# Dilated attention stage: scores from two-head products in 64x64 tiles, and the high half of y taken earlier on ScalarE

## The chip, the cores and the metric

The kernel runs on one core of a Trainium2 chip. The metric is the device time of one execution in microseconds (us), given as the median of several runs of the same program. Beside those runs one further execution was taken with the hardware profiler; its rows are the ones quoted below.

## The reference, cut to what matters

The model has three parts in a row: a dilated attention over tokens, a windowed causal attention, and a routed feed-forward layer. Only the first is touched here. It takes every second token of each 128-token segment, so that a segment holds 64 queries and 64 keys, projects them to q, k and v with 16 heads of 32 numbers, and attends inside the segment, in fp32:

```python
xs = x.reshape(B, -1, SEGMENT_SIZE, D)[:, :, ::DILATION, :]
qkv = jnp.einsum('bnld,ed->bnle', xs, Wqkv) + b_qkv
scores = jnp.einsum('bnqhd,bnkhd->bnhqk', q, k) * scale     # per segment n
attn = jax.nn.softmax(scores, axis=-1)
out = jnp.einsum('bnhqk,bnkhd->bnqhd', attn, v).reshape(B, N, L, D)
out = jnp.einsum('bnld,ed->bnle', out, Wout) + b_out
```

There are 4096 selected tokens of 512 numbers, 64 segments of 64 tokens.

## The kernel before, in words

The whole program is three stages in turn, `dilated_attention`, `causal_attention` and `routed_experts`; each is written per engine as one in-order instruction stream, with semaphores between the engines. The order on every engine is written out by hand in functions called `iteration`.

The dilated stage works on pairs: a pair is two tiles of 128 tokens (index `a` is 0 or 1), so four segments of 64 tokens (`s` is the segment in a tile), and there are 16 pairs (`p` is 0 to 15). It is pipelined over two pairs: in one iteration TensorE does the front of pair p and the back of pair p-1. Its order in the steady loop is

- `project_qk(p)` (L379): q and k transposed, 96 products of 256 columns in fp32r, into PSUM banks 0 to 3; bank i may be overwritten once `exp_done` says that the exponentials of pair p-1 in it are done;
- `transpose_probs(p-1, 0)` (L402), `project_v(p, 0)` (L391), `weigh_values(p-1, 0)` (L424), `project_v(p, 1)`, `transpose_probs(p-1, 1)`;
- `scores(p, 0)` and `scores(p, 1)` (L413), into banks 0 and 1 for tile 0 and banks 2 and 3 for tile 1;
- `weigh_values(p-1, 1)` (L424), into bank 5;
- `project_out(p-1, 0)` and `project_out(p-1, 1)` (L436), which wait for `y_lo_done`, the low half of y in the same tile, and for `v_taken`.

For the scores the keys of a segment lie in `k_blk` as a block diagonal: for each group of 128 feature rows (`ft` is 0 to 3) there are four heads of 32 rows, and four column blocks of 64 keys, of which a head's rows hold its own keys and zeros elsewhere (the zeros are written once, by GpSimd, L158). One product takes q of one segment as stationary (128 rows, 64 columns) and 256 columns of `k_blk` as moving data. The two segments of a tile go to the two halves of the output partitions, so each product uses a tile of the array of 128 rows by 64 columns. A tile needs 8 such products; an fp32 product shows as two records in the profile. `s_full` is raised after the first bank (4 products) and after the second.

VectorE (`iteration`, in order): scale the probabilities of pair p-1, take the transposed ones, `take_v(p, 0)` (L304), `y_low(p-1, 0)` (L321), then `maxima(p, 0)` and `maxima(p, 1)` (L327, four reductions, one for each bank, each behind `s_full`), `take_v(p, 1)` (waits for `weigh_values(p-1, 1)`), `y_low(p-1, 1)`, and the two `take_out` (L335).

ScalarE: `take_qk(p)` (L230 q, L239 k into `k_blk`, 16 instructions of 32 partitions), `y_high(p-1, 0)` (L253), `exps(p, 0)` (L247: 16 exponentials, 8 for each bank, each behind `max_done`), `y_high(p-1, 1)`, `exps(p, 1)`.

y is split in a high half (rounded to fp32r, ScalarE, `y_high`) and a low half (the rest, VectorE, `y_low`, behind `y_hi_done`), since `project_out` is made of fp32r products of both.

GpSimd splits the next x (L164, L166, behind `v_full`), adds a bias to the finished tile (`add_bo`, L174, behind `h1_done`), and splits and stores two chunks of expert weights in each iteration (L177 to L190, 32 chunks in all; four of them are left for the end of the stage). SyncE loads x and stores the results.

Of the kernel before, what the change touches and what calls it, by code (L numbers as in the profile page):

```python
# [6 lines left out]
ACT, ALU, AX = mybir.ActivationFunctionType, mybir.AluOpType, mybir.AxisListType  # L7

P = 128
D = 512  # L10
KT = D // P
NH, HD = 16, 32
NG = 4
SEG = 64
T = 32 * P
NTILE = T // P
PAIR = 2 * P
# [15 lines left out]
def dilated_attention(nc, x_pairs, wqkv, bqk, bv, wout, bout, bo_sb, h1_dram, h1b_dram, h1_stored, h1_out, next_h1, wa_parts, ident, early_loads, wb, wb_parts,  # L33
# [9 lines left out]
    with ctx:  # L43
        sb = lambda name, shape, dt=F32: ctx.enter_context(nc.sbuf_tensor("a_" + name, shape, dt))
        sem = lambda name: ctx.enter_context(nc.semaphore("a_" + name))
        bank = [ctx.enter_context(nc.psum_tensor(f"a_bank{i}", [P, 512], F32)) for i in range(8)]
# [10 lines left out]
        x_hi = sb("x_hi", [P, KT, PAIR], F32R)  # L57
        x_lo = sb("x_lo", [P, KT, PAIR], F32R)
        q_T = sb("q_T", [P, KT, PAIR])
        k_blk = sb("k_blk", [P, 4, KT, 4, SEG])  # L60
        v_blk = [sb(f"v_blk{a}", [P, 2, 8, 64]) for a in range(2)]
        neg_max = [sb(f"neg_max{a}", [P, NH]) for a in range(2)]
        probs = [sb(f"probs{a}", [P, NH, SEG]) for a in range(2)]
        probs_T = sb("probs_T", [P, 8, P])
        sums = [sb(f"sums{a}", [P, NH]) for a in range(2)]
# [16 lines left out]
        s_full, max_done, exp_done = sem("s_full"), sem("max_done"), sem("exp_done")  # L82
# [3 lines left out]
        out_full, h1_done = sem("out_full"), sem("h1_done")  # L86
        next_h1_in = sem("next_h1_in")

        pool_held = sem("pool_held")
        h1b_done, h1b_stored = sem("h1b_done"), [sem(f"h1b_stored{a}") for a in range(2)]  # L90
        chunk_in, chunk_hi_done, chunk_lo_done, chunk_stored = sem("chunk_in"), sem("chunk_hi_done"), sem("chunk_lo_done"), sem("chunk_stored")

# [124 lines left out]
        @block.scalar  # L217
        def _(act):
            for c in range(5):
                act.wait_ge(w_in[c], 16)  # L220
                nc.scalar.copy(his[c], stage[c]).then_inc(w_hi_done, 1)
            act.wait_ge(scaled_bias, 1)
            act.wait_ge(zeroed, 3)

            def take_qk(p):

                for i in range(2):
                    act.wait_ge(qk_full, 4 * p + i + 1)
                    for ft in (2 * i, 2 * i + 1):
                        last = nc.scalar.activation(q_T[:, ft, :], bank[i][:, (ft % 2) * PAIR:(ft % 2 + 1) * PAIR],  # L230
                                                    ACT.Identity, bias=bqk_sb[:, ft:ft + 1], scale=SCALE)
                    last.then_inc(q_taken, 1)
                for i in range(2):
                    act.wait_ge(qk_full, 4 * p + i + 3)
                    for ft in (2 * i, 2 * i + 1):
                        for h in range(4):
                            r = slice(HD * h, HD * h + HD)
                            src = bank[2 + i][r, (ft % 2) * PAIR:(ft % 2 + 1) * PAIR]
                            last = nc.scalar.activation(k_blk[r, :, ft, h, :], src.rearrange("p (s k) -> p s k", s=4),  # L239
                                                        ACT.Identity, bias=bqk_sb[r, 4 + ft:5 + ft])  # L240
                    last.then_inc(k_taken, 1)

            def exps(p, a):
                for i in range(2):
                    act.wait_ge(max_done, 4 * p + 2 * a + i + 1)
                    for h in range(8 * i, 8 * i + 8):
                        last = nc.scalar.activation(probs[a][:, h, :], bank[2 * a + i][:, (h % 8) * SEG:(h % 8 + 1) * SEG],  # L247
                                                    ACT.Exp, bias=neg_max[a][:, h:h + 1], accum_out=sums[a][:, h:h + 1])
                    last.then_inc(exp_done, 1)

            def y_high(p, a):
                act.wait_ge(pv_full, 2 * p + a + 1)
                nc.scalar.copy(y_hi[a][:].rearrange("p k t -> p (k t)"), bank[5][:]).then_inc(y_hi_done, 1)  # L253

            def iteration(p, new, old):
                if new:
                    take_qk(p)
                if old:
                    y_high(p - 1, 0)
                if new:  # L260
                    exps(p, 0)
                if old:
                    y_high(p - 1, 1)
                if new:
                    exps(p, 1)

            iteration(0, True, False)
            with act.Fori(1, NPAIR) as p:
                iteration(p, True, True)
            iteration(NPAIR, False, True)  # L270

        @block.vector
# [92 lines left out]
        def _(pe):  # L365
# [40 lines left out]
            def scores(p, a):  # L406
                pe.wait_ge(q_taken, 2 * (p + 1))
                pe.wait_ge(k_taken, 2 * (p + 1))
                for i in range(2):
                    for ft in (2 * i, 2 * i + 1):  # L410
                        for s in range(2):
                            c = (ft % 2) * PAIR
                            last = nc.tensor.matmul(bank[2 * a + i][64 * s:64 * s + 64, c:c + PAIR],  # L413
                                                    q_T[:, ft, a * P + s * SEG:a * P + (s + 1) * SEG],
                                                    k_blk[:, 2 * a + s, ft, :, :].rearrange("p h k -> p (h k)"), start=True, stop=True)
                    last.then_inc(s_full, 1)

            def weigh_values(p, a):
                pe.wait_ge(pT_taken, 4 * p + 2 * a + 2)
                pe.wait_ge(v_taken, 2 * p + a + 1)  # L420
                for hp in range(8):
                    for s in range(2):
                        r, c = hp % 2, (hp // 2) * P + s * SEG
                        last = nc.tensor.matmul(bank[5][64 * r:64 * r + 64, c:c + SEG], v_blk[a][:, s, hp, :],  # L424
                                                probs_T[:, hp, s * SEG:(s + 1) * SEG], start=True, stop=True)
                last.then_inc(pv_full, 1)

            def project_out(p, a, new):
# [11 lines left out]
            def iteration(p, new, old, first_old=False):  # L440
                if new:
                    project_qk(p, not old)
                if old:
                    transpose_probs(p - 1, 0, first_old)
                if new:
                    project_v(p, 0, not old)
                if old:
                    weigh_values(p - 1, 0)
                if new:
                    project_v(p, 1, not old)  # L450
                if old:
                    transpose_probs(p - 1, 1, first_old)
                if new:
                    scores(p, 0)
                    scores(p, 1)
                if old:
                    weigh_values(p - 1, 1)
                    project_out(p - 1, 0, new)
                    project_out(p - 1, 1, new)
# [939 lines left out]
def build(nc, a, out):  # L1399
# [10 lines left out]
    with ExitStack() as ctx:  # L1410
# [27 lines left out]
        with nc.sbuf_tensor("chunk_lo", [P, D], F32R) as chunk_lo:  # L1438
            dilated_attention(nc, a["x_pairs"], a["wqkv"], a["bqk"], a["bv"], a["wout"], a["bout"], small["bo"], h1_dram, h1b_dram, h1_stored, h1_out, next_h1,
                              wa_parts, small["ident"], loads(SMALL), (a["wq"], a["wkv"], a["wo"]), wb_parts, a["w12"], chunk_parts + (chunk_lo[:],), halves_dram)  # L1440
# [53 lines left out]
```

## Time and profile before

| | us |
|---|---|
| median of 3 runs (lowest, highest) | 1530.68 (1528.19, 1533.86) |
| profiled execution, its own time | 1524.62 |
| its span, first to last instruction | 1523.1 |
| busy: TensorE products | 1392.8 (91%) |
| busy: TensorE weight loads | 1080.5 (71%) |
| busy: VectorE | 814.6 (53%) |
| busy: ScalarE | 777.1 (51%) |
| busy: GpSimd | 615.2 (40%) |
| scores of the dilated stage (L413), 512 records | 58.8 |

The profiled execution's own time is 1.5 us above its span, and 0.4% below the median of the runs. Lines are those of the kernel before. In the rows PE is TensorE's products, PEld its weight loads, DVE VectorE, ACT ScalarE, POOL GpSimd. A product's row gives the tile of the array that it uses as rows*columns (`128*64`) and its moving data (`128x256`). Records of products overlap in the pipeline, so what one costs is read from the starts, not from its length.

### The profile page before, as it was taken

The numbers are of one execution on the slowest core, as the hardware profiler recorded it, in microseconds if no ns is written. First come the engines' busy times: TensorE is split into PE (matmuls) and PEld (weight loads), VectorE is DVE, ScalarE is ACT, GpSimd is POOL, SyncE is SP. The second block draws the span as 40 slices with busy tenths as digits, with TensorE's granted clock in tenths as the row PEclk, the third lists the DMA queues.
The fourth block names the chain that finished last, engine by engine and source line by source line (L and its number), as shares of the span: only waits on it lengthen the run. The fifth ranks groups of instructions, "written<-read, shape, count | busy, mean of one in ns | idle before, by whom it ended". The sixth has DMA issues, their size and how long they took to land. (4 is left out here: it accounts for less than half of the span.)

```text
span 1523.1 us, 31019 instructions
## 1 busy us (share of the span) xinstructions
PE 1392.8 (91%) x9617; PEld 1080.5 (71%) x9650; DVE 814.6 (53%) x1574; ACT 777.1 (51%) x2986; POOL 615.2 (40%) x736
## 2 busy tenths in 40 slices
PE   7999999999999459999999999994389999999995
PEld 6888888888888347787778787773356666666663
DVE  5455544554455347777777777764533333333332
ACT  6665756576666137776767777771122222222221
POOL 2244454445446512322323232322635555555553
PEclk9999999999999779999999999996599999999998
DMA  7132232323332341212121212216885455555553
GB/s 262 63 104 83 90 124 100 100 83 112 116 103 76 132 144 56 76 62 76 62 77 61 83 61 77 71 54 179 189 203 94 95 97 97 94 88 96 94 91 61
DMA packets 73099, 151.69 MB, mean 100 GB/s; under 512 B 13424, under 2 KB 15088, under 8 KB 72688
## 3 DMA queue, kind: packets, MB, share of 16 engines
q0 software_dynamic: 32256, 79.78, 22.2%
q1 hardware_dynamic: 40816, 71.56, 14.2%
q8 instruction: 16, 0.26, 0.1%
q14 instruction: 11, 0.09, 0.0%
HBM read 81.81 MB, written 69.50 MB: 99 GB/s over the span
## 5 line engine op out<-in xcount | busy, mean ns | idle before, releaser
L653 ACT ACTIVATE b_probs<-b_bank,b_neg_max 128x128 f32<-128x128 f32 x512 | 179.8, 407 | 60.9 <-DVE b_neg_max L754 60.9
L247 ACT ACTIVATE a_probs<-a_bank,a_neg_max 128x64 f32<-128x64 f32 x512 | 154.1, 413 | 77.0 <-DVE a_neg_max L327 77.0
L1326 PE MATMUL d_bank<-halves,d_xg_T_hi 128*128 x576 | 188.2, 408 | 2.3 <-DVE d_xg_T_lo L1250 2.3
L1150 POOL DMA_INDIRECT out<-d_y,d_idx_out x72 | 116.0, 1612 | 139.3 <-DMA out<-d_y,d_idx_out 96.6
L580 POOL TENSOR_TENSOR b_rstd<-b_var,b_minus_half 128x1 f32<-128x1 f32 x64 | 35.2, 550 | 322.9 <-DVE b_var L713 320.1
L379 PE MATMUL a_bank<-a_x_hi,wqkv_hi 128*128 128x256 f32 x512 | 145.4, 284 | 11.0 <-DVE wqkv_lo L286 10.2
L1342 PE MATMUL d_bank<-weights_arena,d_hidden_T 128*128 x288 | 143.1, 620 | 7.8 <-issue 5.3
L379 PE MATMUL a_bank<-a_x_lo,wqkv_hi 128*128 128x256 f32 x512 | 145.1, 283 | 0.0
L379 PE MATMUL a_bank<-a_x_hi,wqkv_lo 128*128 128x256 f32 x512 | 145.0, 283 | 0.0
L247 ACT ACTIVATION_READ_ACCUMULATOR a_probs<-a_bank,a_neg_max 128x1 f32 x512 | 138.9, 306 | 0.0
L239 ACT ACTIVATE a_k_blk<-a_bank,a_bqk_sb 32x256 f32<-32x256 f32 x256 | 119.5, 467 | 31.5 <-PE a_bank L379 28.3
L1254 DVE TENSOR_TENSOR d_hidden<-d_gate,d_bank 128x256 f32<-128x256 f32 x72 | 30.3, 421 | 188.8 <-ACT d_gate L1092 188.8
L653 ACT ACTIVATION_READ_ACCUMULATOR b_probs<-b_bank,b_neg_max 128x1 f32 x512 | 126.0, 246 | 0.0
L1326 PEld LDWEIGHTS d_bank<-halves,d_xg_T_hi 128*128 128x128 f32 x576 | 103.9, 190 | 24.6 <-issue 4.8
L1092 ACT ACTIVATE d_gate<-d_bank 128x256 f32<-128x256 f32 x72 | 27.7, 384 | 179.8 <-PE d_bank L1326 179.8
L292 DVE COPY a_probs_T<-a_bank 128x512 f32<-128x512 f32 x64 | 41.4, 687 | 144.4 <-PE a_bank L402 144.3
L1326 PE MATMUL d_bank<-halves,d_xg_T_lo 128*128 x288 | 114.3, 397 | 0.0
L379 PEld LDWEIGHTS a_bank<-a_x_hi,wqkv_hi 128*128 128x128 f32 x512 | 97.8, 191 | 11.6 <-issue 11.0
L379 PEld LDWEIGHTS a_bank<-a_x_lo,wqkv_hi 128*128 128x128 f32 x512 | 97.9, 191 | 0.6
L1141 POOL DMA_INDIRECT d_xg<-xn_dram,d_idx_in x72 | 73.3, 1017 | 62.0 <-POOL d_idx_in L1138 59.9
L379 PEld LDWEIGHTS a_bank<-a_x_hi,wqkv_lo 128*128 128x128 f32 x512 | 97.8, 191 | 0.0
L174 POOL TENSOR_TENSOR a_h1b<-h_out,small_bo 128x512 f32<-128x512 f32 x32 | 49.1, 1537 | 114.0 <-DVE h_out L335 113.9
(198 smaller groups left out, 3562.3 us busy)
## 6 DMA issues: line engine op xcount, KB each, us to landing
halves<-halves_dram POOLq DMA_DIRECT2D x16, 1024.0 KB, 13.5
a_x_raw<-x_pairs SPq DMA_DIRECT2D x16, 512.0 KB, 4.1
weights_arena<-w POOLq DMA_DIRECT2D x32, 256.0 KB, 3.3
h_dram<-h_out SPq DMA_DIRECT2D x32, 256.0 KB, 2.0
h1b_dram<-a_h1b SPq DMA_DIRECT2D x32, 256.0 KB, 4.1
halves_dram<-chunk_hi POOLq DMA_DIRECT2D x32, 256.0 KB, 2.3
halves_dram<-chunk_lo POOLq DMA_DIRECT2D x32, 256.0 KB, 2.9
next_h<-h_dram SPq DMA_DIRECT2D x32, 256.0 KB, 2.8
```

What stands on the lines that cost most here:

```text
L174: pool.tensor_tensor(h1b[a][:], h1[a][:], bo_sb[:], ALU.add).then_inc(h1b_done, 1)
L239: last = nc.scalar.activation(k_blk[r, :, ft, h, :], src.rearrange("p (s k) -> p s k", s=4), ACT.Identity, bias=bqk_sb[r, 4 + ft:5 + ft])
L247: last = nc.scalar.activation(probs[a][:, h, :], bank[2 * a + i][:, (h % 8) * SEG:(h % 8 + 1) * SEG], ACT.Exp, bias=neg_max[a][:, h:h + 1] ...
L292: nc.vector.tensor_copy(probs_T[:, 4 * i:4 * i + 4, :].rearrange("p h q -> p (h q)"), bank[4 + i][:]).then_inc(pT_taken, 1)
L379: last = nc.tensor.matmul(dst, w[:, kt, e:e + P], x[:, kt, :], start=n == 0, stop=n == 3 * KT - 1)
L580: pool.tensor_tensor(out[:], var[:], minus_half[:], ALU.pow).then_inc(done, 1)
L653: last = nc.scalar.activation(probs[:, g, j, :], bank[g][:, j * P:(j + 1) * P], ACT.Exp, bias=neg_max[:, h:h + 1], accum_out=sums[:, h:h + 1])
L1141: pool.indirect_dma_start(xg[slot][:], None, xn_dram, bass.IndirectOffsetOnAxis(idx_in[slot][:, 0:1], 0)).then_inc(xg_in[slot], 16)
L1150: pool.indirect_dma_start(out_dram, bass.IndirectOffsetOnAxis(idx_out[par][:, 0:1], 0), y[par][:], None, compute_op=ALU.add).then_inc(adde ...
L1254: V.tensor_tensor(hidden[par][:], gate[par][:], bank[2 + par][:, PAIR:2 * PAIR], ALU.mult).then_inc(hidden_done, 1)
L1326: last = nc.tensor.matmul(bank[2 + par][:], x[:, kt], w, start=n == 0, stop=n == 3 * KT - 1)
L1342: last = nc.tensor.matmul(bank[6 + par][:], hidden_T[:, ft], w3[:, bass.ds(e * EXP3 + ft * D, D)], start=ft == 0, stop=ft == 1)
```

## The change

Four edits. `k_blk` is half as wide: two column blocks of 64 keys instead of four, head h of a group going to block h % 2. The scores of a tile become 16 products instead of 8: for each `ft`, segment `s` and half `i` of the 128 rows (two heads), with 64 rows and 64 columns of q as stationary and 128 columns of `k_blk` as moving data; the half `i` chooses the bank, so both banks of a tile are finished at the end, and `s_full` is raised twice there. A `sem_inc` stands on TensorE's stream ahead of them. As a bank now holds heads 4 ft + 2 i and 4 ft + 2 i + 1, `weigh_values` picks the transposed probabilities in another order (same products, same sizes). On ScalarE `exps` is done a bank at a time, and `y_high(p-1, 1)` stands after the first bank of tile 0 instead of after the second.

```diff
-        k_blk = sb("k_blk", [P, 4, KT, 4, SEG])
+        k_blk = sb("k_blk", [P, 4, KT, 2, SEG])
...
-        pool_held = sem("pool_held")
+        pool_held, pe_held = sem("pool_held"), sem("pe_held")
...
-                            last = nc.scalar.activation(k_blk[r, :, ft, h, :], src.rearrange("p (s k) -> p s k", s=4),
+                            last = nc.scalar.activation(k_blk[r, :, ft, h % 2, :], src.rearrange("p (s k) -> p s k", s=4),
...
                 if new:
-                    exps(p, 0)
+                    exps(p, 0, 0)
                 if old:
                     y_high(p - 1, 1)
                 if new:
-                    exps(p, 1)
+                    exps(p, 0, 1)
+                    exps(p, 1, 0)
+                    exps(p, 1, 1)
...
             def scores(p, a):
                 pe.wait_ge(q_taken, 2 * (p + 1))
                 pe.wait_ge(k_taken, 2 * (p + 1))
-                for i in range(2):
-                    for ft in (2 * i, 2 * i + 1):
-                        for s in range(2):
-                            c = (ft % 2) * PAIR
-                            last = nc.tensor.matmul(bank[2 * a + i][64 * s:64 * s + 64, c:c + PAIR],
-                                                    q_T[:, ft, a * P + s * SEG:a * P + (s + 1) * SEG],
-                                                    k_blk[:, 2 * a + s, ft, :, :].rearrange("p h k -> p (h k)"), start=True, stop=True)
-                    last.then_inc(s_full, 1)
+                pe.sem_inc(pe_held, 1)
+                for ft in range(KT):
+                    for s in range(2):
+                        for i in range(2):
+                            r = slice(64 * i, 64 * i + 64)
+                            last = nc.tensor.matmul(bank[2 * a + i][64 * s:64 * s + 64, ft * P:(ft + 1) * P],
+                                                    q_T[r, ft, a * P + s * SEG:a * P + (s + 1) * SEG],
+                                                    k_blk[r, 2 * a + s, ft, :, :].rearrange("p h k -> p (h k)"), start=True, stop=True)
+                            if ft == KT - 1 and s == 1:
+                                last.then_inc(s_full, 1)
...
-                for hp in range(8):
-                    for s in range(2):
-                        r, c = hp % 2, (hp // 2) * P + s * SEG
-                        last = nc.tensor.matmul(bank[5][64 * r:64 * r + 64, c:c + SEG], v_blk[a][:, s, hp, :],
-                                                probs_T[:, hp, s * SEG:(s + 1) * SEG], start=True, stop=True)
+                for ft in range(KT):
+                    for r in range(2):
+                        for s in range(2):
+                            c = ft * P + s * SEG
+                            last = nc.tensor.matmul(bank[5][64 * r:64 * r + 64, c:c + SEG], v_blk[a][:, s, 2 * ft + r, :],
+                                                    probs_T[:, 4 * r + ft, s * SEG:(s + 1) * SEG], start=True, stop=True)
```

## Rows read from the trace of the kernel before

**Rows 1.** Busy time by stretch: the middle of the dilated stage (columns named first).

```profile
core 0: us, PE busy (x) PEld busy (x) DVE busy (x) ACT busy (x) POOL busy (x), PEclk, DMA share, GB/s
55.00:500.00 445.00, 438.13 (x3672) 376.58 (x3668) 223.97 (x405) 287.00 (x1268) 206.63 (x201) 1.00 0.30 99
```

**Rows 2.** Timeline of PE, pair 8: start us, length us, line, count, [idle before, releaser].

```profile
297.71 1.20 PE L424 MATMUL a_bank<-a_probs_T,a_v_blk 128*64 128x64 f32 x32
298.84 0.50 PE L391 MATMUL a_bank<-wqkv_hi,a_x_hi 128*128 128x512 f32 x1
...
302.71 3.67 PE L413 MATMUL a_bank<-a_k_blk,a_q_T 128*64 128x256 f32 x32
306.21 1.15 PE L424 MATMUL a_bank<-a_probs_T,a_v_blk 128*64 128x64 f32 x32
307.29 0.50 PE L436 MATMUL a_bank<-a_wo_hi,a_y_hi 128*128 128x512 f32 x1
...
309.70 0.39 PE L436 MATMUL a_bank<-a_wo_lo,a_y_hi 128*128 128x512 f32 x1
309.93 0.39 PE L436 MATMUL a_bank<-a_wo_hi,a_y_lo 128*128 128x512 f32 x1
310.76 0.47 PE L436 MATMUL a_bank<-a_wo_hi,a_y_hi 128*128 128x512 f32 x1 [0.44 <-DVE a_y_lo L321]
```

**Rows 3.** Timeline of PE, the scores of the next pair.

```profile
333.69 3.67 PE L413 MATMUL a_bank<-a_k_blk,a_q_T 128*64 128x256 f32 x32
```

**Rows 4.** Timeline of DVE, the same iteration as rows 2.

```profile
298.95 1.73 DVE L304 TENSOR_TENSOR a_v_blk<-a_bank,a_bv_sb 64x256 f32<-64x256 f32 x4 [1.39 <-PE a_bank L424]
300.71 0.69 DVE L321 TENSOR_TENSOR a_y_lo<-a_bank,a_y_hi 128x512 fp32r<-128x512 f32 x1
...
303.84 0.69 DVE L327 TENSOR_REDUCE a_neg_max<-a_bank 128x8 f32<-128x512 f32 x1 [0.17 <-PE a_bank L413]
...
307.47 1.73 DVE L304 TENSOR_TENSOR a_v_blk<-a_bank,a_bv_sb 64x256 f32<-64x256 f32 x4 [0.35 <-PE a_bank L424]
309.92 0.69 DVE L321 TENSOR_TENSOR a_y_lo<-a_bank,a_y_hi 128x512 fp32r<-128x512 f32 x1 [0.72 <-ACT a_y_hi L253]
310.55 0.69 DVE L335 TENSOR_TENSOR h_out<-a_bank,a_bout_sb 128x512 f32<-128x512 f32 x1
```

**Rows 5.** Timeline of ACT, the same iteration.

```profile
304.56 0.32 ACT L247 ACTIVATE a_probs<-a_bank,a_neg_max 128x64 f32<-128x64 f32 x1 [4.96 <-DVE a_neg_max L327]
...
306.89 0.36 ACT L247 ACTIVATE a_probs<-a_bank,a_neg_max 128x64 f32<-128x64 f32 x1
...
309.21 0.68 ACT L253 CAST a_y_hi<-a_bank 128x512 fp32r<-128x512 f32 x1
...
314.03 0.53 ACT L247 ACTIVATE a_probs<-a_bank,a_neg_max 128x64 f32<-128x64 f32 x1
...
316.62 0.84 ACT L230 ACTIVATE a_q_T<-a_bank,a_bqk_sb 128x256 f32<-128x256 f32 x2 [1.98 <-PE a_bank L379]
```

**Rows 6.** Timeline of PE cut at 303.00: the first two pairs of rows 2's scores.

```profile
302.71 0.65 PE L413 MATMUL a_bank<-a_k_blk,a_q_T 128*64 128x256 f32 x4
```

**Rows 7.** Timeline of PE, scores of the causal stage, cut at 722.05, 722.25, 722.47, whole.

```profile
721.99 0.39 PE L885 MATMUL b_bank<-b_kT,b_qT 32*128 32x128 f32 x4
...
721.99 0.50 PE L885 MATMUL b_bank<-b_kT,b_qT 32*128 32x128 f32 x8
...
721.99 0.73 PE L885 MATMUL b_bank<-b_kT,b_qT 32*128 32x128 f32 x16
...
721.99 1.17 PE L885 MATMUL b_bank<-b_kT,b_qT 32*128 32x128 f32 x32
723.09 0.50 PE L840 MATMUL b_bank<-wq_hi,b_xT_hi 128*128 128x512 f32 x1
```

**Rows 8.** Timeline of PE, the end of pair 0's scores.

```profile
34.55 0.36 PE L379 MATMUL a_bank<-a_x_hi,wqkv_hi 128*128 128x256 f32 x1 [0.81 <-ACT a_probs L247]
```

**Rows 9.** Timeline of POOL, an iteration and the end of the stage.

```profile
302.16 1.04 POOL L164 CAST a_x_hi<-a_x_raw 128x1024 fp32r<-128x1024 f32 x1 [4.53 <-PE a_bank L391]
...
497.78 1.31 POOL L174 TENSOR_TENSOR a_h1b<-h_out,small_bo 128x512 f32<-128x512 f32 x1 [4.07 <-DVE h_out L335]
...
528.32 2.49 POOL L174 TENSOR_TENSOR a_h1b<-h_out,small_bo 128x512 f32<-128x512 f32 x2
```

More of the change, by code:

```diff
@@ L238, in take_qk, with exps @@
                             src = bank[2 + i][r, (ft % 2) * PAIR:(ft % 2 + 1) * PAIR]
-                            last = nc.scalar.activation(k_blk[r, :, ft, h, :], src.rearrange("p (s k) -> p s k", s=4),
+                            last = nc.scalar.activation(k_blk[r, :, ft, h % 2, :], src.rearrange("p (s k) -> p s k", s=4),
                                                         ACT.Identity, bias=bqk_sb[r, 4 + ft:5 + ft])
                     last.then_inc(k_taken, 1)
-            def exps(p, a):
-                for i in range(2):
[L245 to L249, printed above, removed]
+            def exps(p, a, i):
+                act.wait_ge(max_done, 4 * p + 2 * a + i + 1)
+                for h in range(8 * i, 8 * i + 8):
+                    last = nc.scalar.activation(probs[a][:, h, :], bank[2 * a + i][:, (h % 8) * SEG:(h % 8 + 1) * SEG],
+                                                ACT.Exp, bias=neg_max[a][:, h:h + 1], accum_out=sums[a][:, h:h + 1])
+                last.then_inc(exp_done, 1)
             def y_high(p, a):
@@ L408, in scores @@
                 pe.wait_ge(k_taken, 2 * (p + 1))
-                for i in range(2):
-                    for ft in (2 * i, 2 * i + 1):
-                        for s in range(2):
-                            c = (ft % 2) * PAIR
-                            last = nc.tensor.matmul(bank[2 * a + i][64 * s:64 * s + 64, c:c + PAIR],
-                                                    q_T[:, ft, a * P + s * SEG:a * P + (s + 1) * SEG],
-                                                    k_blk[:, 2 * a + s, ft, :, :].rearrange("p h k -> p (h k)"), start=True, stop=True)
-                    last.then_inc(s_full, 1)
+                pe.sem_inc(pe_held, 1)
[8 more added lines that the diff above has]
+                                last.then_inc(s_full, 1)
             def weigh_values(p, a):
```

## The prediction

> **What bounds the kernel now.** I read the busy time by stretch first: in the middle of the dilated stage TensorE's products are busy 438.13 of 445.00 us at the full granted clock (1.00, which is 2.4 GHz), ScalarE 287 and VectorE 224 [rows 1]. So the stage is as long as TensorE's stream, and what counts is each product's place in it. The timeline of PE then gives one iteration: from one pair's scores to the next pair's, 302.71 to 333.69, is 30.98 us [rows 2, 3], and the only pause in it worth naming is ahead of the second output projection, which starts at 310.76 behind VectorE's y_lo [rows 2]. The first projection's last product starts at 309.93, 0.23 after the one before it, so the second could have started at 310.16: 0.60 us are lost there. The timelines of DVE and ACT say why: y_lo (309.92) waits for y_hi, which ScalarE takes at 309.21, after 16 exponentials that began at 304.56 [rows 4, 5]. Weigh_values had its result two microseconds earlier.
>
> I count from the start of the scores, S = 302.71. Today the second projection starts at S + 8.05.
>
> **The scores.** Today 32 records take 306.21 - 302.71 = 3.50 us [rows 2]. Four records reach 0.65 us from the start and 32 reach 3.67 [rows 2, 6], so each further pair costs 3.02 / 14 = 0.216 us: the two column tiles run side by side, 256 columns each. After the change there are 64 records of 128 columns in four tiles. No row shows 64x64 tiles. The nearest is the causal stage, whose scores are fp32 products of the same 128 columns in four row tiles: 8, 16 and 32 records reach 0.50, 0.73 and 1.17 us, so each further four records cost 0.67 / 6 = 0.112 us, and the whole burst takes 723.09 - 721.99 = 1.10, that is 8 x 0.112 and 0.20 more for its start and the change of tile shape behind it [rows 7]. Half of the pair's 0.216 gives the same step (0.108), so I take sixteen groups of four: 16 x 0.112 + 0.20 = 1.99 us. Ends: two tiles at a time, 32 x 0.112 + 0.20 = 3.78; no overlap at all, 64 x 0.112 + 0.20 = 7.37; and below, 16 x 0.108 with no extra, 1.73.
>
> The Trainium skill (TensorE: Matmul & The Clock Gate, Measured speedup vs the span model) gives four row tiles 3.07 times the speed of one, not four times. By that the 7.17 us of records in turn would become an estimated 2.33, and the forecast below some 3.5 us later. The trace has 32 x 0.112 / 1.10 = 3.25 times for the whole short burst [rows 7], so it agrees about a burst, and the difference is the 0.20 that I count once for a burst twice as long.
>
> **Weigh_values behind them** now follows another tile shape. The same 32 records take 1.08 us behind the scores and 1.13 behind a 128x128 projection (306.21 to 307.29, 297.71 to 298.84) [rows 2]; I take 1.13. Its new order has the same products, so nothing else. It ends at S + 3.12 (today S + 4.58), and the first projection (2.87, from 307.29 to 310.16) at S + 5.99. The added sem_inc is unseen in the rows: between 0 and two further burst starts of 0.20. I take 0, since TensorE turns out to have 0.32 us to spare below.
>
> **y_high.** If only the scores changed, the gain would be lost: y_hi would still be taken after 16 exponentials, and the second projection would start where it does now. The move puts it after 8. The first maximum starts at S + 1.13 today; the last group of tile 0 would start at 0.08 + 7 x 0.112 (taking 0.08 of the 0.20 at the front), a record lasts 0.27 (1.17 less the last group's start), and 0.05 is the gap today between a record's end and the reduction, so S + 1.19: both banks come together, but as late as the first comes now. ScalarE starts 0.72 after that (303.84 to 304.56), takes 8 exponentials in 2.33 (304.56 to 306.89) [rows 4, 5] and reaches y_high at S + 4.24. Its new wait is for weigh_values, whose result is there by about S + 3.3 (its end, and 0.18 as between 307.29 and 307.47), so it holds nothing up; behind it stand 24 exponentials, which would all be late if the products came later than S + 4.24. y_hi is usable 0.71 on (309.21 to 309.92), S + 4.95. No DMA moves with it.
>
> What is late next is VectorE: four reductions at 0.63 each (y_lo to the next instruction, 309.92 to 310.55), since the second tile's scores no longer arrive after them, then take_v, 1.76 until y_lo may start (298.95 to 300.71) [rows 4]. That is S + 1.19 + 2.52 + 1.76 = S + 5.47 for y_lo, and the projection follows 0.84 later, as 309.92 to 310.76 [rows 2, 4]: S + 6.31. TensorE is ready at S + 5.99, so 0.32 of waiting stays.
>
> **The sum.** 8.05 - 6.31 = 1.74 us for each iteration that has scores and a back half: pairs 1 to 15, so 26.1. Pair 0 gains nothing: there project_qk waits for the first exponentials already (0.81 us idle) [rows 8], and they come 0.06 later. I write 26. Bounds: with VectorE quicker than I think, TensorE's own 8.05 - 5.99 = 2.06, 30.9 us; with the four tiles at 0.136 a step (weigh_values' 32 records in 1.08, times four [rows 2]), the first maximum comes 0.16 later and the gain is 1.58, 23.7 us.
>
> What hides the rest: ScalarE's last exponential starts at 314.03 and its next work at 316.62 after a 1.98 us wait [rows 5]; that wait shrinks to about 0.2, and is followed by others. GpSimd waits 4.53 us in each iteration for a product of TensorE and 4.07 at the last one [rows 9]; the first is set inside TensorE's unchanged part, the second shrinks to 2.3. Its tail of four chunks until 528.32 starts with the last tiles and moves with them. The zeroing of k_blk is halved, at the very start beside the loads.
>
> The profiled execution took 1524.62 us, so by it 1498.6. It lies 0.4% below the median of the runs, 1530.68, against which the result will stand: **1504.7 us**. A difference of 0.5% (7.7 us) is about what can be told from none.
>
> **Rivals.**
> Row halves in turn (slight gain). If two tiles of one column half can't run together, groups of two cost 0.112: scores 3.66 to 3.78, TensorE ready at about S + 7.7, y_lo in time. The gain is the shortened wait alone, 0.3 to 0.4 us, some 5 us in all: 1526. For it: no row has row and column tiles at once. Against: each alone overlaps fully [rows 6, 7].
> No overlap in 64x64 tiles (slower). Then the scores take 7.37 and the second projection starts at S + 11.37: 3.3 us later, fifteen times, and about 3 for pair 0: 53 us, 1584. It decides from scores of 4.05 us on (8.05 less 2.87 and 1.13), 16 steps of 0.24. Against it are the same rows.
> The gain is given back at the stage's end. If GpSimd's chunks set the end whatever TensorE does, the time stays at 1530. Against: it waits for TensorE in each iteration [rows 9].
>
> **How the numbers follow.** Forecast, with both paces of the four tiles, 0.80; row halves in turn 0.10; no overlap 0.06; given back 0.04. The forecast alone is faster by over 0.5%: 0.80; the first and third rivals lie within it: 0.14; slower 0.06. Range: 30.9 us gained from the profiled execution's own time is 1494; 23.7 from the median is 1507, 3 more for the runs' spread and 5 for a VectorE chain that is 0.3 us an iteration longer is 1515. The rivals, 2 in 10, lie outside.
>
> **What would show it.** L413 with 1024 records on 64*64 tiles, four starting together, about 2.0 us from the first to weigh_values; 29.2 us from scores to scores; y_high after 8 exponentials with no wait; the second projection still waiting 0.3 us for y_lo. Wrong would be: starts in twos or singly, or a wait of ScalarE for weigh_values, or a longer GpSimd tail behind the last projection.

## The result and the profile after

The changed kernel takes **1504.01 us** (median of four runs, 1502.42 to 1505.04) against 1531.69 for the kernel before, of which a fourth run was taken beside it (1528.19 to 1533.86). The ratio is 0.9827, 95% interval 0.9814 to 0.9839. The profiled execution of after took 1504.12 us, so it stands for the median; that of before lies 7 us under its own. Those 7 us lie behind the dilated stage: from the first product of the causal stage to the end of the span, before's execution spent 981.2 us, after's 988.2, and the experiments' below 984 to 990. So what the change did is read up to that product, which starts at 541.91 before and at 514.38 after: 27.5 us earlier, as the medians say (27.7).

The page of after begins with the span and the busy times by engine:

```profile
span 1502.6 us, 32075 instructions
...
PE 1374.6 (91%) x10161; PEld 1074.2 (71%) x10162; DVE 809.6 (54%) x1574; ACT 775.6 (52%) x2986; POOL 612.3 (41%) x736
```

Before, PE was busy 1392.8 us in 9617 records, so there are 544 more records and 18 us less. Of the records, 16 x 32 = 512 are the scores'; the other 32 are mask products of the causal stage, of which the trace of before has 96 and that of after 128, so they are missing in the first and not new in the second.

Now the iteration that answers to [rows 2 to 5]. First PE: the scores, weigh_values, the first product of the first projection, its last, the first of the second, and the next scores.

```profile
258.86 1.98 PE L415 MATMUL a_bank<-a_k_blk,a_q_T 64*64 64x128 f32 x64
260.76 1.20 PE L428 MATMUL a_bank<-a_probs_T,a_v_blk 128*64 128x64 f32 x32
261.89 0.50 PE L440 MATMUL a_bank<-a_wo_hi,a_y_hi 128*128 128x512 f32 x1
...
264.54 0.39 PE L440 MATMUL a_bank<-a_wo_hi,a_y_lo 128*128 128x512 f32 x1
265.00 0.47 PE L440 MATMUL a_bank<-a_wo_hi,a_y_hi 128*128 128x512 f32 x1
...
287.94 1.98 PE L415 MATMUL a_bank<-a_k_blk,a_q_T 64*64 64x128 f32 x64
```

Times are counted from the start of the scores, S = 258.86. Weigh_values starts at S + 1.90 (3.50 before), the first projection at S + 3.03 (4.58), the second at S + 6.14 (8.05). Scores to scores is 29.08 us, where it was 30.98. One gap is left: 264.54 to 265.00 is 0.46, and between two products of a projection that run without a wait it is 0.23.

DVE and ACT in the same iteration (ACT: the first exponential, y_high, the exponential behind it, and the next pair's q_T):

```profile
260.01 2.48 DVE L328 TENSOR_REDUCE a_neg_max<-a_bank 128x8 f32<-128x512 f32 x4 [0.20 <-PE a_bank L415]
262.41 1.72 DVE L305 TENSOR_TENSOR a_v_blk<-a_bank,a_bv_sb 64x256 f32<-64x256 f32 x4
264.17 0.69 DVE L322 TENSOR_TENSOR a_y_lo<-a_bank,a_y_hi 128x512 fp32r<-128x512 f32 x1
```

```profile
260.74 0.31 ACT L246 ACTIVATE a_probs<-a_bank,a_neg_max 128x64 f32<-128x64 f32 x1 [5.00 <-DVE a_neg_max L328]
...
263.06 0.62 ACT L252 CAST a_y_hi<-a_bank 128x512 fp32r<-128x512 f32 x1
263.53 0.37 ACT L246 ACTIVATE a_probs<-a_bank,a_neg_max 128x64 f32<-128x64 f32 x1
...
270.88 0.84 ACT L230 ACTIVATE a_q_T<-a_bank,a_bqk_sb 128x256 f32<-128x256 f32 x2
```

y_high stands at S + 4.20 with no wait in brackets, and y_lo follows VectorE's own take_v without one (before, it waited 0.72 us for y_hi [rows 4]). So the second projection now seems to be late by VectorE's own row of work (four maxima, take_v, y_lo); the experiments below test that. ScalarE's 1.98 us wait ahead of q_T [rows 5] is gone.

Pair 0 has no second projection, and there something else shows. PE, the scores of pair 0 and the product behind them, which answers to [rows 8]:

```profile
29.01 1.98 PE L415 MATMUL a_bank<-a_k_blk,a_q_T 64*64 64x128 f32 x64
33.50 0.36 PE L380 MATMUL a_bank<-a_x_hi,wqkv_hi 128*128 128x256 f32 x1 [2.52 <-ACT a_probs L246]
```

And stretches of after: length, busy time and count of PE, PEld, DVE, ACT and POOL, then the granted clock (1.00 is 2.4 GHz, 0.50 is 1.2), DMA share, GB/s.

```profile
33.50:34.70 1.20, 1.20 (x10) 1.20 (x11) 1.11 (x5) 1.20 (x11) 0.00 (x0) 1.00 0.72 212
34.70:38.10 3.40, 3.40 (x18) 3.40 (x18) 1.56 (x3) 3.40 (x26) 0.00 (x0) 0.50 0.43 161
55.00:470.00 415.00, 413.86 (x4149) 367.48 (x4148) 219.45 (x404) 282.52 (x1241) 205.42 (x200) 1.00 0.32 106
```

The exponentials that project_qk waits for come no sooner than before, so the faster scores turned 0.81 us of idling into 2.52. Behind it TensorE's clock is at the lower level for 3.4 us. From pair 0's scores to pair 1's it takes 26.22 us, where it took 24.69: 1.53 us lost. In the middle of the stage TensorE is busy 413.86 of 415 us, at the full clock.

### The profile page after: what moved, and what is told of

It is laid out like the page before. It is cut to its first block and busy times, and to the rows that moved or that the text cites. A ratio compares the mean times of both kernels' runs of the same rounds, so it can differ in the third digit from the quotient of the medians.

```text
span 1502.6 us, 32075 instructions
## 1 busy us (share of the span) xinstructions
PE 1374.6 (91%) x10161; PEld 1074.2 (71%) x10162; DVE 809.6 (54%) x1574; ACT 775.6 (52%) x2986; POOL 612.3 (41%) x736
## 5 line engine op out<-in xcount | busy, mean ns | idle before, releaser
L380 PE MATMUL a_bank<-a_x_hi,wqkv_hi 128*128 128x256 f32 x512 | 145.7, 285 | 12.5 <-DVE wqkv_lo L287 10.0
L1258 DVE TENSOR_TENSOR d_hidden<-d_gate,d_bank 128x256 f32<-128x256 f32 x72 | 30.3, 421 | 188.6 <-ACT d_gate L1096 188.6
L664 ACT COPY b_probs_T<-b_bank 128x512 f32<-128x512 f32 x128 | 66.1, 603 | 52.3 <-PE b_bank L897 52.3
```

What stands on the lines that cost most here:

```text
L380: last = nc.tensor.matmul(dst, w[:, kt, e:e + P], x[:, kt, :], start=n == 0, stop=n == 3 * KT - 1)
L664: nc.scalar.copy(probs_T[:, g, :], bank[g][:]).then_inc(pT_taken, 1)
L1258: V.tensor_tensor(hidden[par][:], gate[par][:], bank[2 + par][:, PAIR:2 * PAIR], ALU.mult).then_inc(hidden_done, 1)
```

## The experiments

The theory: the two parts carry one gain between them. The tiles free TensorE 1.6 us an iteration, and only the earlier y_high lets the second projection use them, until VectorE's y_lo sets it. Rivals: the tiles alone bring it; ScalarE still sets the second projection; the tiles overlap only when issued in turn over all four. Ratios are to the kernel before, run on the same chip beside them: 1531.5 us for the tiles alone, the move alone, the row halves in turn and y_high behind 12, and 1530.5 for the rest.

**The tiles alone**: y_high goes back behind all 16 exponentials.

```diff
                 if new:
                     exps(p, 0, 0)
+                    exps(p, 0, 1)
                 if old:
                     y_high(p - 1, 1)
                 if new:
-                    exps(p, 0, 1)
```

> The changed kernel with y_high put back behind sixteen exponentials. Theory A (each iteration is paced by the start of the second output projection, which waits for the later of TensorE and y_lo): scores still take 1.9 us, y_hi comes at about 7.2 us after the scores' start (1.88 + 16 x 0.29 + 0.71), the second projection starts at about 8.1 us as before the change and waits some 2 us for it; no gain, 1531 to 1534 us (pair 0 loses 1.5 as in the changed kernel). Rival (the two edits add up, TensorE's shorter scores are gained by themselves): 15 x 1.5 = 23 us, 1508 us.

Measured: 1536.8 us, 1.004 (1.0027 to 1.0053), so 0.4% slower than before. PE, DVE and ACT in one iteration, whose scores start at 274.52:

```profile
280.20 0.39 PE L440 MATMUL a_bank<-a_wo_hi,a_y_lo 128*128 128x512 f32 x1
282.59 0.47 PE L440 MATMUL a_bank<-a_wo_hi,a_y_hi 128*128 128x512 f32 x1 [2.00 <-DVE a_y_lo L322]
```

```profile
281.75 0.69 DVE L322 TENSOR_TENSOR a_y_lo<-a_bank,a_y_hi 128x512 fp32r<-128x512 f32 x1 [1.95 <-ACT a_y_hi L252]
```

```profile
281.05 0.67 ACT L252 CAST a_y_hi<-a_bank 128x512 fp32r<-128x512 f32 x1
```

The second projection starts at S + 8.07, where it was before: the faster scores have only made the wait longer, 2.00 us where it was 0.44, and scores to scores is 31.00 as before. So the tiles alone bring nothing. Pair 0 does not lose the 1.5 us that the expectation had for it: its pause is 2.52 us here too, but the clock stays up, and pair 0's scores to pair 1's are 24.68 us. Why slower: in three of the fifteen iterations the clock falls right behind the wait for y_lo, and these take 32.6 us, 3 x 1.6 = 4.8 together. One of them, the stretch with the wait (the second projection starts at 62.39) and the next, in the columns used above for after:

```profile
59.00:63.30 4.30, 2.31 (x11) 1.60 (x10) 1.89 (x4) 4.30 (x29) 0.18 (x1) 1.00 0.00 0
63.30:66.70 3.40, 3.40 (x10) 2.62 (x9) 0.00 (x0) 2.96 (x21) 1.11 (x1) 0.50 0.23 82
```

**The move alone**: the kernel before, with its old tiles, and y_high behind 8 exponentials (`exps` takes the bank as an argument, as in the changed kernel).

```diff
...
                 if new:
-                    exps(p, 0)
+                    exps(p, 0, 0)
                 if old:
                     y_high(p - 1, 1)
                 if new:
-                    exps(p, 1)
+                    exps(p, 0, 1)
+                    exps(p, 1, 0)
+                    exps(p, 1, 1)
```

> The kernel before with only y_high moved behind eight exponentials. Theory A: the wait of 0.60 us ahead of the second projection goes, nothing else: 15 x 0.6 = 9 us, 1522 to 1523 us, and TensorE has no wait there. Rival (edits add up): what the tiles do not give, some 4 us, 1527 us. Second rival (ScalarE now waits for weigh_values in front of 24 exponentials, and gives it back): no change, 1531 us.

Measured: 1519.4 us, 0.9935 (0.9909 to 0.9961). The end of the first projection and the start of the second on PE, and y_high on ACT:

```profile
274.22 0.39 PE L437 MATMUL a_bank<-a_wo_hi,a_y_lo 128*128 128x512 f32 x1
274.45 0.39 PE L437 MATMUL a_bank<-a_wo_hi,a_y_hi 128*128 128x512 f32 x1
```

```profile
302.01 0.59 ACT L252 CAST a_y_hi<-a_bank 128x512 fp32r<-128x512 f32 x1 [0.35 <-PE a_bank L425]
```

The projections follow each other at 0.23, with no wait. Scores to scores is 30.32, 0.67 less than before, of which 0.60 is the wait itself; a first product behind a wait also takes 0.47 where the others take 0.39, and those 0.08 go with it. ScalarE now does wait for weigh_values, 0.35 us, as the old scores are slow, and it costs nothing. So each part alone gives 0 and 0.67 an iteration, and both together 1.91: most of the gain, 1.24 of the 1.91, comes only when both are there.

**Row halves in turn**: for each tile of 128 tokens all products of one half of the rows (two heads of each four), then all of the other, with `s_full` raised after each half.

```diff
-                for ft in range(KT):
-                    for s in range(2):
-                        for i in range(2):
+                for i in range(2):
+                    for ft in range(KT):
+                        for s in range(2):
...
-                            if ft == KT - 1 and s == 1:
-                                last.then_inc(s_full, 1)
+                    last.then_inc(s_full, 1)
```

> The changed kernel with the loops turned round: all products of the upper row half of a tile, then all of the lower half, with s_full after each. Theory A (the gain is that row halves run side by side, and the array takes products in the order in which they are issued): two tiles at a time, scores 3.6 to 3.8 us, about 1526 us. Rival 1 (it is the narrower moving data, not the overlap of row halves): 1.9 us, 1504 us. Rival 2 (each tile of the array has a queue of its own, so the lower half starts as soon as it is issued): between 2 and 3 us, 1505 to 1515 us.

Measured: 1508.1 us, 0.9865 (0.9835 to 0.9896); the scores take 2.52 us. PE's scores in this kernel, with the view ended at 260.50, 260.90, 261.50, and whole; then in after, ended at 258.90 and 259.30 (the count is of the records that had started by then):

```profile
260.43 0.33 PE L415 MATMUL a_bank<-a_k_blk,a_q_T 64*64 64x128 f32 x2
...
260.43 0.65 PE L415 MATMUL a_bank<-a_k_blk,a_q_T 64*64 64x128 f32 x8
...
260.43 1.33 PE L415 MATMUL a_bank<-a_k_blk,a_q_T 64*64 64x128 f32 x28
...
260.43 2.59 PE L415 MATMUL a_bank<-a_k_blk,a_q_T 64*64 64x128 f32 x64
```

```profile
258.86 0.34 PE L415 MATMUL a_bank<-a_k_blk,a_q_T 64*64 64x128 f32 x4
...
258.86 0.67 PE L415 MATMUL a_bank<-a_k_blk,a_q_T 64*64 64x128 f32 x16
```

In after four records start at once, and 16 within 0.44 us, as the changed loops issue them. Here two start, eight have started after 0.47 us, and then it goes faster: 28 after 1.07, where twos at 0.112 would give 19 or 20. Only 16 records belong to the first half, in two tiles of the array. By their pace the starts fall into four rows of eight pairs, one row for each half; they begin 0, 0.50, 1.00 and 1.50 us after the first start, and a row lasts 0.82 us from its first start to its last. So when the second half begins, three pairs of the first are still to start: the array takes a product of a free tile ahead of one that was issued sooner and waits. This is the expectation's second rival (2 to 3 us, 1505 to 1515), and its theory of two tiles at a time is refuted. The Trainium skill (TensorEngine Tiling (Array Packing), Key Properties) says that tiles work independently of each other. That agrees with these counts. The Trainium skill (TensorE: Matmul & The Clock Gate, Part 3: Packing small matmuls — row/col tiling) has matmuls start strictly in the order of issue. On that these counts speak otherwise.

**y_high behind 12** exponentials, and **behind 5**, in the changed kernel: does ScalarE still set the second projection? (`exps` is given the range of heads of a bank that it takes.)

```diff
...
                     exps(p, 0, 0)
+                    exps(p, 0, 1, range(0, 4))
                 if old:
                     y_high(p - 1, 1)
                 if new:
-                    exps(p, 0, 1)
+                    exps(p, 0, 1, range(4, 8))
```

> The changed kernel with y_high behind twelve exponentials instead of eight. Theory A: y_hi four exponentials (1.16 us) later, so y_lo starts at about 6.1 us after the scores' start instead of 5.3 and the second projection at 6.9 instead of 6.1: 15 x 0.77 = 11.6 us slower than the changed kernel, 1515 to 1516 us. Rival (y_hi is no longer what the projection waits for in any position): 1504 us.

```diff
...
-                    exps(p, 0, 0)
+                    exps(p, 0, 0, range(0, 5))
                 if old:
                     y_high(p - 1, 1)
                 if new:
+                    exps(p, 0, 0, range(5, 8))
                     exps(p, 0, 1)
```

> The changed kernel with y_high behind five exponentials instead of eight. Theory A: VectorE, not ScalarE, is what the second projection still waits for, so an earlier y_hi changes nothing: 1504 us, y_lo at the same 5.3 us after the scores' start. Rival (y_hi still sets it): 0.23 us for each iteration, 3.4 us, 1500 to 1501 us.

Measured: 1515.5 us, 0.9901 (0.9880 to 0.9922), behind 12, and 1504.7, 0.9830 (0.9815 to 0.9845), behind 5. PE and DVE with y_high behind 12, scores at 263.91:

```profile
270.79 0.47 PE L443 MATMUL a_bank<-a_wo_hi,a_y_hi 128*128 128x512 f32 x1 [0.81 <-DVE a_y_lo L325]
```

```profile
269.95 0.69 DVE L325 TENSOR_TENSOR a_y_lo<-a_bank,a_y_hi 128x512 fp32r<-128x512 f32 x1 [0.77 <-ACT a_y_hi L254]
```

Now y_lo waits for ScalarE again, the projection starts at S + 6.88, 0.74 later than in after, and an iteration takes 29.83. Behind 5, y_high comes 0.9 us sooner and nothing follows from it: the second projection starts at S + 6.14 as in after, and an iteration takes 29.10. At 8 it is VectorE that is last.

**The fourth maximum behind y_low**: VectorE takes three maxima, take_v and y_lo, then the last maximum, whose exponentials come only after 24 others.

```diff
...
-                    maxima(p, 0)
-                    maxima(p, 1)
+                    maxima(p, 0, 0)
+                    maxima(p, 0, 1)
+                    maxima(p, 1, 0)
                 if old:
                     take_v(p, 1)
                     y_low(p - 1, 1)
+                if new:
+                    maxima(p, 1, 1)
```

> The changed kernel with the fourth reduction on VectorE put behind y_low of the pair before. Theory A (what is left of the wait ahead of the second projection is VectorE's four reductions and take_v in front of y_low): y_lo 0.5 us earlier, the wait of 0.23 us goes, 15 x 0.23 = 3.4 us, 1500 to 1501 us. Rival (ScalarE's y_hi or TensorE itself sets it now): no change, 1504 us.

Measured: 1500.5 us, 0.9806 (0.9793 to 0.9820). DVE, and the two projections on PE, with scores at 285.15:

```profile
286.31 1.89 DVE L327 TENSOR_REDUCE a_neg_max<-a_bank 128x8 f32<-128x512 f32 x3 [0.20 <-PE a_bank L417]
288.36 1.73 DVE L305 TENSOR_TENSOR a_v_blk<-a_bank,a_bv_sb 64x256 f32<-64x256 f32 x4 [0.17 <-PE a_bank L430]
290.12 0.69 DVE L322 TENSOR_TENSOR a_y_lo<-a_bank,a_y_hi 128x512 fp32r<-128x512 f32 x1
```

```profile
290.83 0.39 PE L442 MATMUL a_bank<-a_wo_hi,a_y_lo 128*128 128x512 f32 x1
291.06 0.40 PE L442 MATMUL a_bank<-a_wo_hi,a_y_hi 128*128 128x512 f32 x1
```

The last wait is gone (0.23 between the projections), and an iteration takes 28.77, 0.32 less than after: some 0.24 of wait and 0.08 of a slow first product.

**Filling the pause of pair 0**: ten products of 512 columns behind the first scores, into a bank that later products overwrite; their result is not used.

```diff
+                if new and not old:
+                    for n in range(10):
+                        nc.tensor.matmul(bank[5][:], w_hi[:, 0, 0:P], w_hi[:, 0, 2 * D:3 * D], start=True, stop=True)
```

> The changed kernel with ten more products (512 columns each, into a bank that nobody reads at that time) behind the scores of pair 0, where TensorE idles 2.5 us. They add nothing to the result. Theory A (that pause lets the granted clock fall to 1.2 GHz for the products behind it): the clock stays at 2.4 GHz there, the 96 projection products of pair 1 take 11.4 us instead of 12.9, the stage is 1.5 us shorter, 1502.5 us. Rival (the fall of the clock does not hang on the pause): 12.9 us again, 1504 us.

Measured: 1502.8 us, 0.9815 (0.9800 to 0.9830). PE in pair 0, then the stretch that answers to after's slow one:

```profile
28.72 1.98 PE L415 MATMUL a_bank<-a_k_blk,a_q_T 64*64 64x128 f32 x64
30.62 2.56 PE L462 MATMUL a_bank<-wqkv_hi 128*128 128x512 f32 x10
33.22 0.36 PE L380 MATMUL a_bank<-a_x_hi,wqkv_hi 128*128 128x256 f32 x1
```

```profile
34.50:37.90 3.40, 3.40 (x31) 3.40 (x30) 1.47 (x3) 3.40 (x26) 0.00 (x0) 1.00 0.43 161
```

31 records in 3.4 us at the full clock, where after has 18. Pair 0's scores to pair 1's are 24.69 us again, as before the change. The time itself moves by less than the interval; the 1.53 us are read from the profile. One profile each: the clock fell behind the open pause in five of six kernels, and in neither of the two whose pause is filled. So the pause matters, but does not bring the fall each time.

**Both**, the late maximum and the filled pause:

> The changed kernel with both: the fourth reduction behind y_low, and the pause of pair 0 filled with ten products whose result is not used. Theory A: 3.4 + 1.5 = 4.9 us, 1499 us. Rivals: one of the two alone, 1500.6 or 1502.5 us.

Measured: 1499.24 us (1497.17 to 1502.11), 0.9796 (0.9783 to 0.9810), the lowest of all; its interval lies just below that of after, and overlaps that of the late maximum alone. Pair 0 takes 24.69 and an iteration 28.77.

## Why the prediction came out, point by point

The time hit (1504.7 forecast, 1504.01 measured). Its largest term, the gain of an iteration, rests on a mechanism that the experiments bear out; that it hit to 0.7 us is luck, as errors of 1 to 2 us cancelled (under "The sum").

**The scores**: 1.91 us against 1.99. In after a group of four starts every 0.109 us, so sixteen are 1.75, and the start and the change of tile shape cost 0.16 and not the 0.20 taken from the short causal burst. The Trainium skill's factor of 3.07 (TensorE: Matmul & The Clock Gate, Measured speedup vs the span model), by which the estimate was 2.33, doesn't hold for this burst: 64 records in turn at 0.112, a time that no run shows, would be 7.17 us, 3.75 times the measured 1.91.

**Weigh_values** at 1.13, **y_high** at S + 4.20 (4.24 forecast) and no wait of ScalarE: as said.

**VectorE as the next limit**: right in kind, which the 12 and the 5 exponentials and the late maximum show, and 0.17 too long: the first maximum at S + 1.15 (1.19), four maxima in 2.40 (2.52), take_v's 1.76 and the step to TensorE as forecast. So the second projection starts at S + 6.14 (6.31), 0.23 us of wait are left (0.32), and an iteration gains 1.91, not 1.74.

**Pair 0 is the step that failed.** The prediction said that it gains nothing, had its exponentials 0.06 later and took the rest as unchanged. The product behind the pause does come at the same place (33.50 - 29.01 = 4.49; before 34.55 - 30.07 = 4.48), but the longer pause was costed at nothing, and the clock at half speed behind it cost 1.53 us. With the pause filled these are not lost.

**The sum.** Fifteen iterations at 1.91 would be 28.6. In the profiled executions the fourteen from pair 1's scores to pair 15's give 14 x 1.905 = 26.7, where 14 x 1.74 = 24.4 were forecast. From pair 15's scores to the stage's last product only 0.7 is gained, not 1.74: the half-clock stretch in that tail is 13.7 us long in after and 10.2 in before. The tail takes 30.3 us in before, 29.6 in after, and 28.3 with the pause of pair 0 filled, where the stretch is 10.2 long as in before. Both lengths stand among the experiments, whatever their edit. Pair 0 costs 1.5. Against that its scores start 1.1 us sooner, at 29.01 and not 30.07, which the prediction didn't have. It had the halved zeroing of k_blk hidden, beside the loads. The first projection on PE shows where the 1.1 us come from; before, then after:

```profile
10.18 0.55 PE L379 MATMUL a_bank<-a_x_hi,wqkv_hi 128*128 128x256 f32 x1 [10.18 <-DVE wqkv_lo L286]
...
16.08 0.41 PE L379 MATMUL a_bank<-a_x_hi,wqkv_hi 128*128 128x256 f32 x1
16.30 0.32 PE L379 MATMUL a_bank<-a_x_lo,wqkv_hi 128*128 128x256 f32 x1
16.45 0.28 PE L379 MATMUL a_bank<-a_x_hi,wqkv_lo 128*128 128x256 f32 x1
```

```profile
10.00 0.55 PE L380 MATMUL a_bank<-a_x_hi,wqkv_hi 128*128 128x256 f32 x1 [10.00 <-DVE wqkv_lo L287]
...
13.97 0.41 PE L380 MATMUL a_bank<-a_x_hi,wqkv_hi 128*128 128x256 f32 x1
14.19 0.31 PE L380 MATMUL a_bank<-a_x_lo,wqkv_hi 128*128 128x256 f32 x1
14.33 0.28 PE L380 MATMUL a_bank<-a_x_hi,wqkv_lo 128*128 128x256 f32 x1
```

The first product starts 0.18 us sooner. Most of the rest is a change of pace: the products start 0.21 us apart at first, which is also their pace in after's stretch at a granted clock of 0.50, and 0.12 apart from 14.3 us on in after but only from 16.4 on in before. The full pace comes between 12.5 and 15.5 us in the kernels with the half-size k_blk and at 16.4 in both with the full one. What sets it stays open, and the halved zeroing was not tried alone.

Together 26.7 + 0.7 - 1.5 + 1.1 = 27.0 at the stage's end, against 26 forecast: 2.3 more from the iterations, 1.0 less in the tail, 1.5 less in pair 0 and 1.1 more at the start. The price of the added sem_inc was taken as 0; a kernel without it was not tried.

**The rivals.** Row halves in turn: refuted for the order of the changed loops, as four records start at once; and even when issued in turn they overlap in part. No overlap: refuted by 1.91 us. Given back at the stage's end: refuted, the causal stage starts 27.5 us earlier.

## What to carry to other kernels

When an operation gets faster, ask of each place where it stands what the next instruction waits for: in the iterations the gain came through only together with an earlier y_high, and in pair 0 the faster scores only made a longer pause. A pause on TensorE can have a second price that its own length doesn't show, so look at the granted clock of the stretch behind it. And when one chain is shortened, name the next by its own rows (here VectorE's), as the last 0.3 us an iteration lay in one reduction that nobody needed yet.

## What the runs showed of the hardware, unexpected

- 64x64 tiles take products out of the order of issue: 64 records issued half by half take 2.52 us, between 1.91 (issued over all four tiles) and the 3.66 to 3.78 that the prediction estimated for two at a time.
- The granted clock fell behind short pauses, though not behind each. In pair 0 a pause of 2.5 us brought 3.4 us at 1.2 GHz in after, with y_high behind 12 and behind 5 and with the late maximum, and one of 1.89 did with the row halves in turn; with the tiles alone 2.52 us brought none there, and its 2.0 us waits brought it in three of fifteen iterations. What decides it stays open; where it fell it cost 1.5 to 1.6 us.
- A projection's first product behind a wait takes 0.47 us against 0.39, so a wait costs 0.08 more than its idle time, fifteen times in this stage: an iteration gained 0.67 us with a wait of 0.60 gone, and 0.32 with one of 0.24.
